# A routed mixture of experts inside a one-core kernel: picks by sort and index operations, gates once, three up banks, scatters in pieces

## What was changed

- The picks of a part are read from the raw logits: `max` gives a row's eight logits sorted, `max_index` their experts; a comparison with the expert's number makes the two one-hot rows. Before, each part was put through the softmax, and two rounds of maximum, comparison and tie-breaking followed.
- The two gates come from the difference of the two largest logits: one exponential on ScalarE and three operations on VectorE for all 16 row tiles, at slot tiles 15 and 17 of the mixture. The three exponentials inside the attention go.
- Part 1 is routed in block 2's last unit and no longer in block 3's first; ranks and slots stand closer behind the picks. Part 3 is likewise done in fewer steps.
- Up products go round three banks (0, 1, 3) and three SiLU tiles; the hidden transposes have bank 2 alone, and TensorE waits for its copy before it writes there again.
- The scatters are spread over the units (3, 3, 4, 6 and 8 of them); part 2's stand in the attention's last unit and no longer in the mixture. Two, not four, gathers of block 1 go ahead of the first root.
- Sums, norms and preparations at the end of the mixture move by one or two tiles.

```diff
-ROUTE_LOGITS_AT = {(2, 1, 6): 0, (3, 0, 1): 1, (3, 2, 9): 2}
-ROUTE_GATES_AT = {(2, 1, 7): (0, 0), (2, 1, 10): (0, 1), (2, 2, 2): (0, 2), (3, 0, 2): (1, 0), (3, 0, 5): (1, 1), (3, 0, 8): (1, 2),
-                  (3, 2, 10): (2, 0), (3, 3, 2): (2, 1), (3, 3, 4): (2, 2)}
-ROUTE_EXP_AT = {(2, 1, 8): 0, (3, 0, 3): 1, (3, 3, 0): 2}
-ROUTE_RANK_AT, ROUTE_SLOTS_AT, ROUTE_TABLE_AT = {(2, 2, 5): 0, (3, 1, 6): 1, (3, 3, 7): 2}, {(2, 2, 6): 0, (3, 1, 7): 1, (3, 3, 8): 2}, (3, 1, 9)
+ROUTE_LOGITS_AT, ROUTE_PICKS_AT = {(2, 1, 6): 0, (2, 3, 8): 1, (3, 2, 9): 2}, {(2, 1, 7): 0, (2, 3, 9): 1, (3, 2, 10): 2}
+ROUTE_RANK_AT, ROUTE_SLOTS_AT, ROUTE_TABLE_AT = {(2, 1, 9): 0, (3, 0, 0): 1, (3, 3, 1): 2}, {(2, 1, 10): 0, (3, 0, 1): 1, (3, 3, 2): 2}, (3, 0, 6)
+SCATTER_BESIDE = {(2, 2): [(0, 0, 3)], (2, 3): [(0, 3, 6)], (3, 0): [(0, 6, 8), (1, 0, 2)], (3, 1): [(1, 2, 8)], (3, 3): [(2, 0, 8)]}
-LAST_GATES_TILES, LAST_EXP_TILE, LAST_RANK_TILE, LAST_SLOTS_TILE, LAST_TABLE_TILE = {8: 0, 9: 1, 11: 2}, 8, 12, 13, 15
+LAST_PICKS_TILE, LAST_RANK_TILE, LAST_SLOTS_TILE, LAST_TABLE_TILE, LAST_EXP_TILE, LAST_GATES_TILE = 8, 10, 11, 13, 15, 17
-SUM_TILE, STATS_TILE, NORM_TILE, XT_TILE = {34: 0, 44: 1}, {35: 0, 45: 1}, {37: 0}, {38: 0}
+SUM_TILE, STATS_TILE, NORM_TILE, XT_TILE = {35: 0, 45: 1}, {36: 0, 45: 1}, {39: 0}, {40: 0}
+UP_BANKS = (0, 1, 3)
...
-                    if L == 2 and (b, gg) in ((2, 2), (3, 1)):
-                        scatter(L2_MOE, b - 2)
+                    if L == 2:
+                        for part, first, end in SCATTER_BESIDE.get((b, gg), ()):
+                            scatter(L2_MOE, part, range(first, end))
...
-                scatter(p, 2)
                 scatter(p, 3)
                 gather(p, 0)
-                gather(p, 1, range(NT))
+                gather(p, 1, range(2))
                 post_root(p, 0)
-                gather(p, 1, range(NT, 2 * NT))
+                gather(p, 1, range(2, 2 * NT))
...
+            def picks(p, part):
+
+                t = gate_tiles(p, part)
+                dve.wait_ge(lg_ready, 2 + part + 1)
+                lg = gate_bank(p, part)[:, 0:NT * E].rearrange("p (a b) -> p a b", b=E)
+                for i in range(NT):
+                    v.max(top_logits[:, t.start + i, :], lg[:, i, :])
+                dve.drain()
+                for i in range(NT):
+                    v.max_index(top_at[:, t.start + i, :], top_logits[:, t.start + i, :], lg[:, i, :])
+                dve.drain()
+                v.tensor_copy(top_f[:, :, :], top_at[:, t, 0:2])
+                dve.drain()
+                v.tensor_tensor(picked[:, t, :, :].rearrange("p t k e -> p (t k) e"),
+                                top_f[:, :, :].rearrange("p t (k e) -> p (t k) e", e=1).to_broadcast([P, NT * 2, E]),
+                                expert_no[:, :].rearrange("p (a b) -> p a b", a=1).to_broadcast([P, NT * 2, E]), ALU.is_equal)
+                dve.drain()
+                v.tensor_tensor(GA[:, t, :], picked[:, t, 0, :], picked[:, t, 1, :], ALU.add).then_inc(picks_ready, 1)
+
+            def route_margins():
+
+                v.tensor_tensor(GM[:, :], top_logits[:, :, 1], top_logits[:, :, 0], ALU.subtract).then_inc(gm_ready, 1)
+
+            def route_gates():
+
+                dve.wait_ge(ge_ready, 3)
+                v.tensor_scalar(G12[:, :, 1], GM[:, :], 1.0, None, ALU.add)
+                dve.drain()
+                v.reciprocal(G12[:, :, 0], G12[:, :, 1])
+                dve.drain()
+                v.tensor_tensor(G12[:, :, 1], GM[:, :], G12[:, :, 0], ALU.mult)
+                dve.drain()
...
                 if (L, b) == (2, 2):
-                    pe.wait_ge(gm_ready, gate_part(L2_MOE, 1) + 1)
+                    pe.wait_ge(slots_ready, 2)
...
-                        at_least(act, hh_ready, n - 1)
-                        a.activation(AS[n % 2], bank[n % 2][:, 0:HID2], ACT.Silu).then_inc(as_ready, 1)
+                        at_least(act, hh_ready, n - 2)
+                        a.activation(AS[n % 3], bank[UP_BANKS[n % 3]][:, 0:HID2], ACT.Silu).then_inc(as_ready, 1)
...
-                    at_least(pe, hh_ready, n - 1)
-                    mm(bank[n % 2][:, :], XST[quad_of(n) % 2][:, i % 4 * P:(i % 4 + 1) * P], MW[:, bass.ds(slab[n], 2 * HID2)],
+                    at_least(pe, hh_ready, n - 2)
+                    mm(bank[UP_BANKS[n % 3]][:, :], XST[quad_of(n) % 2][:, i % 4 * P:(i % 4 + 1) * P], MW[:, bass.ds(slab[n], 2 * HID2)],
                        start=True, stop=True).then_inc(up_ready, 1)

                 def hidden_t(k):
                     pe.wait_ge(hh_ready, tiles_through(k))
+                    at_least(pe, hte_ready, k)
                     for j in range(pair_tiles(k)):
                         for c in range(2):
-                            r = tr(bank[2 + k % 2][:, (2 * j + c) * P:(2 * j + c + 1) * P], HH[k % 2 * 2 + j][:, c * P:(c + 1) * P], ident[:, :])
+                            r = tr(bank[2][:, (2 * j + c) * P:(2 * j + c + 1) * P], HH[k % 2 * 2 + j][:, c * P:(c + 1) * P], ident[:, :])
```

More of the change, by code:

```diff
@@ L168 @@
 GATED_BY = {0: L1_MOE}
-ROUTE_LOGITS_AT = {(2, 1, 6): 0, (3, 0, 1): 1, (3, 2, 9): 2}
-ROUTE_GATES_AT = {(2, 1, 7): (0, 0), (2, 1, 10): (0, 1), (2, 2, 2): (0, 2), (3, 0, 2): (1, 0), (3, 0, 5): (1, 1), (3, 0, 8): (1, 2),
-                  (3, 2, 10): (2, 0), (3, 3, 2): (2, 1), (3, 3, 4): (2, 2)}
-ROUTE_EXP_AT = {(2, 1, 8): 0, (3, 0, 3): 1, (3, 3, 0): 2}
-ROUTE_RANK_AT, ROUTE_SLOTS_AT, ROUTE_TABLE_AT = {(2, 2, 5): 0, (3, 1, 6): 1, (3, 3, 7): 2}, {(2, 2, 6): 0, (3, 1, 7): 1, (3, 3, 8): 2}, (3, 1, 9)
+ROUTE_LOGITS_AT, ROUTE_PICKS_AT = {(2, 1, 6): 0, (2, 3, 8): 1, (3, 2, 9): 2}, {(2, 1, 7): 0, (2, 3, 9): 1, (3, 2, 10): 2}
+ROUTE_RANK_AT, ROUTE_SLOTS_AT, ROUTE_TABLE_AT = {(2, 1, 9): 0, (3, 0, 0): 1, (3, 3, 1): 2}, {(2, 1, 10): 0, (3, 0, 1): 1, (3, 3, 2): 2}, (3, 0, 6)
+SCATTER_BESIDE = {(2, 2): [(0, 0, 3)], (2, 3): [(0, 3, 6)], (3, 0): [(0, 6, 8), (1, 0, 2)], (3, 1): [(1, 2, 8)], (3, 3): [(2, 0, 8)]}
 LAST_AO_TILE, LAST_Y_TILE, LAST_SUM_TILE, LAST_STATS_TILE, LAST_NORM_TILE, LAST_XT_TILE, LAST_LOGITS_TILE = 0, 1, 1, 2, 4, 6, 7
-LAST_GATES_TILES, LAST_EXP_TILE, LAST_RANK_TILE, LAST_SLOTS_TILE, LAST_TABLE_TILE = {8: 0, 9: 1, 11: 2}, 8, 12, 13, 15
-SUM_TILE, STATS_TILE, NORM_TILE, XT_TILE = {34: 0, 44: 1}, {35: 0, 45: 1}, {37: 0}, {38: 0}
-PE_PREP_TILE, DVE_PREP_TILE, ACT_PREP_TILE = {40: 0, 41: 1, 42: 2}, {43: 2}, {40: ["q"], 41: ["k"], 42: ["q1"], 44: ["k1"]}
+LAST_PICKS_TILE, LAST_RANK_TILE, LAST_SLOTS_TILE, LAST_TABLE_TILE, LAST_EXP_TILE, LAST_GATES_TILE = 8, 10, 11, 13, 15, 17
+SUM_TILE, STATS_TILE, NORM_TILE, XT_TILE = {35: 0, 45: 1}, {36: 0, 45: 1}, {39: 0}, {40: 0}
+PE_PREP_TILE, DVE_PREP_TILE, ACT_PREP_TILE = {41: 0, 42: 1, 43: 2}, {43: 2}, {41: ["q"], 42: ["k"], 43: ["q1"], 45: ["k1"]}
+UP_BANKS = (0, 1, 3)
 SECOND_NORM_ITEM, SECOND_XT_ITEM = 2, 6
@@ L406, in build @@
         GA = sb("GA", [P, NB * NT, E], BF16)
+        top_logits = sb("top_logits", [P, NB * NT, E])
+        top_at = sb("top_at", [P, NB * NT, E], mybir.dt.uint32)
+        top_f = sb("top_f", [P, NT, 2])
+        picked = sb("picked", [P, NB * NT, 2, E])
+        pick_pos = sb("pick_pos", [P, GROUP_TILES, 2, E])
+        expert_no = sb("expert_no", [P, E])
         G12 = sb("G12", [P, NB * NT, 2])
@@ L434, in build @@
         XST = [PT[0][:, i, :] for i in range(2)]
-        AS = [PT[0][:, 2, i * HID2:(i + 1) * HID2] for i in range(2)]
+        AS = [PT[0][:, 2 + i // 2, i % 2 * HID2:(i % 2 + 1) * HID2] for i in range(3)]
         HH = [PT[1][:, i // 2, i % 2 * HID2:(i % 2 + 1) * HID2] for i in range(4)]
@@ L565, in prep_bank @@
             return bank[6]
-        def gate_part(p, part):
-            return (0 if p == L1_MOE else 2) + part
         def gate_tiles(p, part):
@@ L752, in _ @@
             g.memset(S1[0], 0.0)
+            g.iota(expert_no[:, :], pattern=[[1, E]], base=0, channel_multiplier=0, allow_small_or_imprecise_dtypes=True)
             g.iota(region[:, :], pattern=[[REGION, E]], base=0, channel_multiplier=0, allow_small_or_imprecise_dtypes=True)
@@ L937, in split_up_bias, with scatter @@
                 pool.drain()
-            def scatter(p, part):
+            def scatter(p, part, some=range(2 * NT)):
                 group, first, end = ROUTED_PARTS[part]
@@ L943, in scatter @@
                 pool.wait_ge(zeroed, 16 * GROUPS)
[L944 to L948, removed]
+                for n in some:
+                    at, k = group * GROUP_TILES + first + n // 2, n % 2
+                    g.indirect_dma_start(slots_x[group], bass.IndirectOffsetOnAxis(ap=IDXS[:, at, k:k + 1], axis=0),
+                                         XG[:, at, :], None).then_inc(scattered[group], 16)
             def gather(p, b, some=range(2 * NT)):
@@ L1164, in unit @@
                             gate_exp(GATED_BY[L], 0)
-                        if L == 2 and (b, g, i) in ROUTE_EXP_AT:
-                            gate_exp(L2_MOE, ROUTE_EXP_AT[b, g, i])
                 sequence(L, unit)
```

(50 more changed lines are left out.)

## What the kernel has to compute

```python
h = _rmsnorm(x, ln2_w).reshape(-1, HID)
logits = jnp.einsum('th,eh->te', h, gate_w)
rprobs = jax.nn.softmax(logits.astype(jnp.float32), axis=-1)
topw, topi = jax.lax.top_k(rprobs, TOPK)            # TOPK = 2
topw = topw / jnp.sum(topw, axis=-1, keepdims=True)
wfull = jnp.zeros((T, E), jnp.float32).at[jnp.arange(T)[:, None], topi].set(topw)
for e in range(E):
    g = jax.nn.silu(h @ w1.T) * (h @ w3.T)
    out = out + jnp.einsum('tf,hf->th', g, w2[e]) * wfull[:, e:e + 1]
```

## The kernel as it stood

| | us |
|---|---|
| median of 3 runs | 1316.97 |
| lowest, highest | 1315.47, 1317.86 |
| profiled execution, its own time | 1319.13 |
| its span in the profile | 1317.1 |
| busy: TensorE (PE) | 1114.6 (85%) |
| busy: VectorE (DVE) | 884.8 (67%) |
| busy: ScalarE (ACT) | 700.3 (53%) |
| busy: GpSimd (POOL) | 336.8 (26%) |

### Its profile

How to read it: one execution, slowest core, us unless ns; L and a number is a source line. 1 busy time by engine, 2 the same in 40 slices (tenths; PEclk the granted TensorE clock), 3 DMA queues, 4 the chain that set the end, 5 groups by cost and what they waited for, 6 DMA issues and landing times.

```text
span 1317.1 us, 23783 instructions
## 1 busy us (share of the span) xinstructions
PE 1114.6 (85%) x7662; PEld 584.3 (44%) x7750; DVE 884.8 (67%) x2457; ACT 700.3 (53%) x1292; POOL 336.8 (26%) x634
## 2 busy tenths in 40 slices
PE   3345899999898999899999999986888878999886
PEld 1232223323355566544455555543454534455455
DVE  5886777787555556666777887687343467668656
ACT  2221677776643444365566666654554444666543
POOL 3342112210020030122233223231343344332112
PEclk7677999999999999899999999999999888999999
DMA  9623322321000012033233322210123321221001
GB/s 284 250 87 108 109 55 92 91 74 37 2 0 1 1 72 56 20 110 111 73 110 95 141 71 70 81 61 3 52 81 100 117 74 53 70 91 37 2 1 33
DMA packets 83811, 98.02 MB, mean 74 GB/s; under 512 B 7435, under 2 KB 71796, under 8 KB 83450
## 3 DMA queue, kind: packets, MB, share of 16 engines
q1 hardware_dynamic: 75562, 89.30, 21.2%
q0 software_dynamic: 2048, 4.20, 1.0%
q10 hardware_dynamic: 6080, 3.02, 0.8%
HBM read 50.38 MB, written 45.22 MB: 73 GB/s over the span
## 4 chain that ended last, share of the span: by engine, by line
PE 51%; issue 18%; DVE 10%; POOL 6%; ACT 5%; DMA 4%; DVEq 3%; POOLq 2%; another core or an unknown queue 1%; SPq 1%; ACTq 0%
PE bank L2029 10%; PE bank L2014 9%; PE bank L1998 8%; PE bank L1979 3%; PE bank L2307 3%; PE bank L2308 3%; PE bank L2320 3%; DMA KS<-scr_k 2%; PE bank L2016 2%; POOL SHARED L959 2%; DVE masked_scores L1490 2%; PE bank L2222 2%; DVE M L1493 1%; PE bank L1911 1%; DVE N L1321 1%
## 5 line engine op out<-in xcount | busy, mean ns | idle before, releaser
L1145 ACT ACTIVATE PT<-bank 128x512 f32<-128x512 f32 (+1 forms) x784 | 426.0, 568 | 288.7 <-PE bank L2016 217.7
L1998 PE MATMUL bank<-KS,QS 125*128 125x512 bf16 (+3 forms) x1024 | 308.7, 330 | 37.9 <-DVE M L1490 13.2
L1493 DVE TENSOR_REDUCE M<-bank 128x1 f32<-128x512 f32 (+2 forms) x400 | 257.6, 684 | 88.4 <-PE bank L1998 50.5
L2014 PE MATMUL bank<-QS,KS 128*128 128x256 bf16 (+1 forms) x953 | 279.7, 322 | 12.4 <-ACT PT L1145 8.2
L1490 DVE CUSTOM_DVE_ANT_0 masked_scores<-bank,maskw 128x384 bf16<-128x384 f32 (+1 forms) x384 | 229.2, 621 | 88.7 <-PE bank L1998 80.2
L2029 PE MATMUL bank<-PT,VA 128*32 128x512 f32 (+3 forms) x2048 | 214.7, 491 | 1.3 <-ACT PT L1145 1.0
L2014 PEld LDWEIGHTS bank<-QS,KS 128*128 128x128 bf16 x1024 | 100.2, 99 | 227.5 <-ACT PT L1145 150.3
L2016 PE MATMUL bank<-identb,maskw 128*128 128x128 bf16 x768 | 149.8, 222 | 15.4 <-DMA QS<-MSB 8.0
L1998 PEld LDWEIGHTS bank<-KS,QS 125*128 125x128 bf16 x1024 | 101.1, 99 | 109.4 <-DVE M L1493 26.8
L865 POOL CAST MS<-M 128x16 bf16<-128x16 f32 x64 | 12.7, 198 | 324.0 <-DVE M L1493 324.0
L2016 PEld LDWEIGHTS bank<-identb,maskw 128*128 128x128 bf16 x768 | 76.3, 99 | 22.3 <-issue 8.3
(11 more groups left out here) (285 smaller groups left out, 1679.4 us busy)
## 6 DMA issues: line engine op xcount, KB each, us to landing
scr_q<-PQ SPq DMA_DIRECT2D x48, 384.0 KB, 3.2
QS<-scr_q SPq DMA_DIRECT2D x64, 288.0 KB
scr_k<-PK SPq DMA_DIRECT2D x24, 384.0 KB, 3.3
KS<-scr_k SPq DMA_DIRECT2D x32, 288.0 KB
slots_x<-S SPq DMA_DIRECT2D x2, 4096.0 KB, 29.9
QS<-MSB SPq DMA_DIRECT2D x192, 4.0 KB
MW<-in_m_w SPq DMA_DIRECT2D x1, 3072.0 KB, 10.9
S<-slots_x SPq DMA_DIRECT2D x46, 64.0 KB
```

The costliest lines, as they stand in the source:

```text
L1145: a.activation(PT[kt % 2][:, js[0]:js[-1] + 1, q0:T], tiles(bank[st_bank(L, g, i)][:, 0:w * len(js)], len(js)), ACT.Exp, scale=c["scale"]) ...
L1493: v.tensor_reduce(M[g % 2][:, t * GH + js[0]:t * GH + js[-1] + 1], tiles(src[:, 0:kl * len(js)], len(js)), AX_X, ALU.max, negate=True).the ...
L1998: r = mm(s, QS[0:ROWS_SHIFT, g * GH + j, t * P:(t + 1) * P], KS[0:ROWS_SHIFT, kv_slot(L, g, j), 0:kl], start=True, stop=not by_pe)
L2014: r = mm(s, KS[:, kv_slot(L, g, j), kt * P:(kt + 1) * P], QS[:, g * GH + j, T - w:T], start=True, stop=not causal)
```

## Expected

TensorE sets the pace in layer 2's second attention's last two blocks and the mixture, delayed by GpSimd's scatters and VectorE's gates. Terms: 8 + 5 + 1 + 4 - 2 = 16 us less, giving 1301 us, between 1292 and 1311.

## On the chip

Run time went down by 1.1%.

The changed kernel takes 1302.77 us (median of 4 runs, 1299.82 to 1304.66) where the kernel before takes 1317.41 us beside it: ratio 0.9885, 95% interval 0.9857 to 0.9913, 14.6 us less. The profiled execution took 1304.66 us, its span is 1302.7 us.

What follows compares the result with a forecast made beforehand.

Steps and rivals of the forecast that it cites:

- the estimate was 2.5 us: Layer 2's second attention, VectorE: one part's picks by sort and index need about 2.5 us, where its gates ran 7.9 us.
- 5 us were forecast: End of layer 2's second attention: 5 us of the loss beyond the split waits recovered through VectorE's shorter picks.
- The 8 us for the scatters: End of layer 2's second attention: TensorE's two split waits, 8.2 us, come back whole as scatter pieces fit GpSimd's idle time.
- the 4 us that the prediction gave to shorter picks and three banks in the mixture: Routed mixture behind layer 2's second attention: shorter picks and three banks for the up products give back 4 us.
- the 2 us set aside for it and for the logits: Mixture: one bank left for hidden transposes and logits squeezed close behind their transposed input cost about 2 us.
- All before the last attention, which starts that much earlier: Whole saving, 16 us, falls before the last attention, whose start moves earlier by that amount.
- The prediction's 1 us: Behind the attention's stall, granted clock averages 0.84 over 22 us, partly at 1.2 GHz; 1 us counted for it.
- The way to the other side: Sort and index cost a microsecond each, TensorE waits for picks, single transpose bank serialises pairs: 1325 us; slower had chance 0.07.

## Review

### Why the prediction was right

The prediction said 1301 us, between 1292 and 1311; measured were 1302.77 us against 1317.41. The direction and the size hold, and the main cause was among the terms, but two terms carried the wrong reason and a give-back was left out.

**The main cause is VectorE's shorter routing.** With the picks by sort and index, the gates done once and the shorter slots and table that go with them put into the kernel before, at its old places and with nothing else, the time fell from 1319.8 to 1308.99 us (ratio 0.9918, 0.9894 to 0.9942), 10.8 of the 14.6 us. Added to a kernel that already had the scatters in pieces, they gave as much: 1317.34 to 1306.48 us. A part's picks take 1.9 to 2.2 us where its gates took 7.9 us with their wait for the exponential; the estimate was 2.5 us. In the attention this gave 5.2 us by the traces (91.1 to 85.9 us), where 5 us were forecast, because the score maxima that free TensorE's banks are no longer queued behind the gates: TensorE's waits for them fell from 5.0 to 1.0 us. In the mixture it gave 3.4 us more; there the waits for VectorE's products before an up product fell from 4.2 to 1.9 us.

**The 8 us for the scatters were the wrong sum.** The prediction put both of TensorE's waits for a row maximum's split, 8.2 us, down to the eight scatters in a row ahead of it. Only the first, 2.9 us, was theirs. The second, 5.4 us, ended behind GpSimd's split, but the split itself had waited 5.96 us for VectorE's maxima, which stood behind the slots and the table of the first group (up to 919.2 us). Both numbers stood in the profile: a wait names its last link, and the link before it has an idle time of its own. In the kernel before (timelines of PE and DVE):

```profile
892.33 0.39 PE L2040 MATMUL bank<-identb,MS 128*12 128x128 bf16 x4 [2.87 <-POOL MS L871]
...
919.03 0.17 DVE L1731 TENSOR_TENSOR IDXG<-S,GB 128x16 uint32<-128x16 f32 x1
919.12 0.68 DVE L1493 TENSOR_REDUCE M<-bank 128x4 f32<-128x512 f32 x1
...
921.22 0.59 PE L2040 MATMUL bank<-identb,MS 128*12 128x128 bf16 x4 [5.36 <-POOL MS L871]
```

The first wait is for the split that GpSimd started at 889.19 us, right behind its last scatter. The runs bear it out: at the old places a wait of 4.9 to 5.0 us stayed with the pieces alone, with the picks alone and with both; with the table moved and the scatters back in rows it was gone. What the pieces are worth depends on the rest. Alone they gave 2.5 us (1317.34 against 1319.87 us; ratio 0.9986, 0.9972 to 1.0, so not clear of noise): part of the time won from GpSimd went into longer waits for VectorE's maxima (2.06 us where it was 1.50, and 0.61 us more at another place). With the picks already there they shorten the attention's end by 4.9 us in the traces, though the medians again differ by 2.5 us. In the changed kernel, with the eight scatters put back in a row, the attention's end took 6.5 us longer and the whole 1308.64 us (ratio 0.9916 against 0.9885, some 4 us, with overlapping intervals): a wait of 3.66 us came back, and behind it TensorE ran more at its lower clock (0.77 from 885 to 895 us, 1.00 with the pieces).

**The new places were worth about 1 us net.** The earlier table, with the new places of parts and ranks, took the 5 us wait away and put 3.2 us in its place: the transposes of a block's output now wait for VectorE, which is busy with the table from 890.27 to 894.49 us. Beside the picks and pieces at the old places the changed kernel's attention takes 1.4 us less (79.6 against 81.0 us); no run moves the table alone.

**The three up banks show no gain in the traces.** Of the 4 us that the prediction gave to shorter picks and three banks in the mixture, 3.4 us came with the picks alone. With two banks put back the mixture took 91.6 us, with three 91.7 us: three banks save 2.3 us of waits for VectorE's product, but the wait for the first block's normalised rows grew from 1.3 to 2.4 us, and behind it the granted clock averaged 0.90 instead of 1.00 over the mixture's last 17 us. The whole times (1306.57 us with two banks, ratio 0.9912 against 0.9885) leave a gain of some 4 us open, as the intervals overlap. The single bank for hidden transposes did not cost what the prediction feared: no wait of these transposes is put down to the bank's copy, and the 2 us set aside for it and for the logits stand against 0.3 us of waiting at the logits and 1.7 us at a rank.

**"All before the last attention, which starts that much earlier" failed.** The mixture's last up product came 17.6 us earlier, the first scores of the last attention only 14.6 us. The chain that runs beside the mixture's end, gathers, sum, norm, projections, their parts through DRAM and back, now ends last: TensorE stood idle 5.3 us. In the kernel before it ended with the mixture, without a wait. The change had itself set this chain's tiles one or two later, about 2 us each by an estimate (91.7 us for 46 tiles), and the prediction left that out. Putting them two earlier, where the kernel before had them or one tile earlier, cut the idle time to 2.6 us, so the later tiles are only part of it; the time, 1302.01 us, moved by less than the runs scatter. So the 2.0 us by which the changed mixture is shorter than that of the picks alone (91.7 against 93.7 us) are given back in full (10.8 against 8.0 us).

**The clock.** In the attention's end TensorE's mean granted clock rose from 0.94 to 0.98 of 2.4 GHz, the upper of its two levels (the lower is 1.2 GHz), with fewer long waits of the engine; the fall behind the last long wait (0.78 from 915 to 925 us) is gone. No run separates what that alone is worth. The prediction's 1 us stays an estimate; another, from these means, is that TensorE lost 0.06 of 91.1 us to the clock before and 0.02 of 79.6 us after, so at most some 4 us less, as it did not work all the time.

The way to the other side, 1325 us by slow sort and index operations, was far off: four sorts take 0.38 us, and an index operation 0.17 us with 0.07 to 0.09 us for loading its values. The Trainium skill ("Vector Engine (DVE) Microarchitecture Reference", section 3.9) says that the sort leaves the eight largest values and that their positions are found by a separate load and find; the trace agrees, with those two instructions for each row tile. That few instructions beat many small ones fits "VectorE: DVE Perf Modes" in the Trainium skill, section "The TRN2 errata", by which each VectorE operation that reads SBUF pays a fixed extra cost; the trace agrees: an operation on two inputs in SBUF takes 0.19 us at 128x32 and 0.69 us at 128x512, 16 times the elements.

How the 14.6 us split beyond the picks is not settled: picks and pieces together at the old places took 1306.48 us (ratio 0.9910) and the whole change has 0.9885, and these intervals overlap, as do those with the picks alone (0.9918) and with the pieces added (0.9910).

### What to carry to other kernels

Follow a wait one link further before pricing it: the engine that is named may itself have been waiting, and only what stands at the root is paid back. Where two engines are late by about the same time, removing one delay may show little until the other is gone (the pieces shortened the attention by 2.5 us without the picks and by 4.9 us with them), so price the two together. And when a stage gets shorter, look for the chain that ran hidden beside it, here the next stage's projections through DRAM, and move its start forward with the stage.

### What the runs showed of the hardware

Eight indirect DMAs in a row on GpSimd, each about 0.96 us with 0.3 us between, are followed by a further pause. The first operation behind them starts at once, the next, behind a drain, comes 2.0 us late in the kernel before, 3.4 us with the picks and 4.1 us in the changed kernel with rows; behind three such DMAs the pause is 0.4 us. There, however, the split starts 3 to 9 us after the last DMA and not at once, so the shorter pause may come from the time that has passed and not from the smaller number. What GpSimd waits for there, no profile names, and no run was made for it.
